# Two-layer cross-attention over 16 batches: rows of maxima sent from another queue, and the order of the work written anew

**Profiler page.** One profiled execution on the slowest core, in us unless ns is written; L12 is line 12 of the kernel. 1 busy time (PEld: TensorE's weight loads), 2 busy tenths in 40 slices (PEclk: granted clock), 3 DMA queues, 4 the chain that ended last, 5 costly groups with the idle time before them and its releaser, 6 DMA issues.

```text
span 741.8 us, 11738 instructions
## 1 busy us (share of the span) xinstructions
PE 671.8 (91%) x3658; PEld 465.0 (63%) x3658; DVE 503.5 (68%) x1467; ACT 394.5 (53%) x589; POOL 370.8 (50%) x225
## 2 busy tenths in 40 slices
PE   5899787999999999998998989999999999988765
PEld 2556554777776767675765757677777676644433
DVE  2147677869796878786784858787878778664120
ACT  3222574656666666656563646657575655555101
POOL 1473566465646464745555544647465554454000
PEclk9999898899999999999998999999999999999879
DMA  8492767585858585859385583959584857522400
GB/s 313 189 151 71 127 154 161 125 180 130 216 122 196 141 190 149 194 148 192 110 198 128 135 189 101 185 150 196 149 195 136 194 127 153 105 90 75 159 22 11
DMA packets 60855, 110.49 MB, mean 149 GB/s; under 512 B 11661, under 2 KB 50125, under 8 KB 60026
## 3 DMA queue, kind: packets, MB, share of 16 engines
q1 hardware_dynamic: 60794, 109.76, 61.6%
HBM read 86.79 MB, written 22.52 MB: 147 GB/s over the span
## 4 chain that ended last, share of the span: by engine, by line
PE 61%; DMA 19%; issue 7%; DVE 6%; SPq 4%; POOL 2%; ACT 1%; POOLq 0%; DVEq 0%; ACTq 0%
PE mx_ps L489 8%; PE o_ps L507 8%; PE work L449 7%; PE work L450 7%; PE work L451 7%; DMA qs<-mt_l 6%; PE work L588 5%; DMA r_dr<-rden 4%; PE work L575 4%; DMA late<-r_dr 3%; PE sc_ps L470 2%; PE sc_ps L474 2%; PE sc_ps L475 2%; POOL pr L1395 2%; PE work L654 2%
## 5 line engine op out<-in xcount | busy, mean ns | idle before, releaser
L894 DVE CUSTOM_DVE_ANT_0 mx_ps<-mx_ps,mask_n 100x361 f32<-100x361 f32 x512 | 271.4, 543 | 122.5 <-PE mx_ps L489 119.3
L1395 POOL TENSOR_TENSOR pr<-pr,mask_t 128x800 f32<-128x800 f32 x128 | 249.6, 1962 | 160.0 <-ACT pr L1155 159.8
L489 PE MATMUL mx_ps<-ks,qs 96*100 96x362 f32 x512 | 183.1, 375 | 14.9 <-DVE mx L894 8.8
L1155 ACT ACTIVATE pr<-sc_ps 128x800 f32<-128x800 f32 x128 | 106.9, 835 | 107.6 <-PE sc_ps L475 57.5
L1164 ACT ACTIVATE pr<-pr 128x1200 f32<-128x1200 f32 x128 | 153.7, 1204 | 14.5 <-POOL pr L1395 10.1
L489 PEld LDWEIGHTS mx_ps<-ks,qs 96*100 96x100 f32 x512 | 86.6, 170 | 46.8 <-issue 15.2
L878 DVE TENSOR_TENSOR pr<-sc_ps,mask_t 128x400 f32<-128x400 f32 x128 | 73.2, 572 | 14.2 <-PE sc_ps L470 9.2
L507 PE MATMUL o_ps<-pr,va 128*32 128x400 f32 (+1 forms) x768 | 77.7, 541 | 1.8 <-ACT pr L1164 1.8
L894 DVE DVE_READ_ACCUMULATOR2_ANT mx<- 100x1 f32 x512 | 72.8, 142 | 0.0
L470 PE MATMUL sc_ps<-qs,ks 98*128 98x400 f32 x128 | 57.7, 451 | 15.5 <-DMA qs<-mt_l 15.5
L588 PE MATMUL work<-n_w,late 128*100 128x512 f32 x128 | 65.8, 607 | 1.5 <-ACT late L1262 1.4
(11 more groups left out here) (121 smaller groups left out, 1134.3 us busy)
## 6 DMA issues: line engine op xcount, KB each, us to landing
qs<-q_dr SPq DMA_DIRECT2D x128, 100.0 KB, 4.7
late<-in_ctx SPq DMA_DIRECT2D x16, 768.0 KB, 4.5
cT<-in_ctxT SPq DMA_DIRECT2D x16, 724.0 KB, 6.0
ks<-k_dr SPq DMA_DIRECT2D x128, 90.5 KB, 4.3
late<-in_ctxT SPq DMA_DIRECT2D x16, 724.0 KB, 5.7
o_dr<-o_s SPq DMA_DIRECT2D x32, 200.0 KB, 3.2
xT<-in_xT SPq DMA_DIRECT2D x16, 200.0 KB, 3.0
q_dr<-q_h SPq DMA_DIRECT2D x16, 200.0 KB, 2.0
```

The source lines that it names most:

```text
L489: nc.tensor.matmul(mx_ps[0:L, n % 2, 0:SP2], qs[p][0:TERMS, g, L * j:L * (j + 1)], ks[p][0:TERMS, g, 0:SP2], start=True, stop=True).then_i ...
L894: V.tensor_tensor_reduce(out=src, in0=src, in1=mask_n[p][:, :], scale=1.0, scalar=-3.0e38, op0=ALU.add, op1=ALU.max, accum_out=mx[p][:, n: ...
L1155: A.activation(pr[:, g % 4, 1:3, :], sc_ps[:, 1:3, 0:JL], ACT.Copy).then_inc(sc_cp, 1)
L1395: G.tensor_tensor(t, t, mask_t[p][:, 1:3, :].unsqueeze(2).to_broadcast([P, 2, J, L]), ALU.add).then_inc(sc_pool, 1)
```

**Starting point.**

- time, median of 2: 744.89 us
- time of the profiled execution: 743.71 us
- its span, mean granted TensorE clock: 741.8 us, 0.963
- busy: TensorE, its weight loads, VectorE, ScalarE, GpSimd: 671.8, 465.0, 503.5, 394.5, 370.8 us
- TensorE busy in 0 to 149 us / 149 to 617 us / 617 to 742 us: 123.2 / 452.6 / 96.0 us
- DMA packets of the one hardware queue: 60,794, 109.76 MB, 61.6% of 16 engines' span
- chain that ended last: PE 61%, DMA 19%, issue 7%, DVE 6%, SyncE's queue 4%

**Task.**

```python
q = x @ Wq + bq;  k = c @ Wk + bk;  v = c @ Wv + bv
scores = einsum("bkgld,bksd->bkgls", q, k) * scale + mask
attn = softmax(scores)
out = einsum("bkgls,bksd->bkgld", attn, v) @ Wo + bo
x1 = layernorm(out + x) * gamma + beta
# second layer, one head of width 512
s1 = (x1 @ w_q.T) @ (c @ w_k.T).T / sqrt(512)
result = x1 + alpha * (softmax(s1) @ (c @ w_v.T)) @ w_o.T
```

**Change tried.**

- The two DMAs of each row of maxima (`maxima_in`) are issued by ScalarE, on its own DMA queue, instead of by SyncE. They stand in ScalarE's list behind other work of it.
- Batches 4 to 12 run in a loop, with a new list of calls for each engine. The same pieces are done as before; pieces of TensorE's work stand in another order, and SyncE's loads too: `ctx_in` now stands just ahead of the first stacks of the next batch.
- Batches 0 to 3 and 13 to 15 have lists written out one call after the other. In the first of them, the folds of the second layer's weights are cut into pieces of 2 matmuls or so, and stand between heads and projections.
- The semaphores of the stacks are split by parity, and the wait of a PSUM bank is set by who used it last in TensorE's own order, instead of by a table.

VectorE's and GpSimd's lists change in the same manner and are not shown. The diff, cut to its core (SyncE's loop, TensorE's start, loop and end, ScalarE's loop, in this order):

```diff
 
     return (8 * b - 8 * par + 16) * dmas
-
-
-def run_steps(body):
-
-    for i in range(STEPS[0], STEPS[1]):
-        body(i, i % 2)
...
-        st_in = [sem(f"st_in{h}") for h in range(2)]
+        st_in = [[sem(f"st_in{h}{p}") for p in range(2)] for h in range(2)]
...
-                def bank(w, piece):
-                    name, count = emptied(w, piece, i)
-                    wait(pe, bank_read.get(name), count)
-                    return work[:, w, :]
...
+            def bank(w, reader, count):
+                if read_by[w]:
+                    pe.wait_ge(*read_by[w])
+                read_by[w] = (reader, count)
+                return work[:, w, :]
+
...
-                def maxima_in(off, half):
-                    if not has(i, off):
-                        return
-                    b, p = i + off, (par + off) % 2
-                    wait(sp, mh_ok[half], b + 1)
-                    wait(sp, ml_ok[half], b + 1)
-                    for row, t in ((TERMS, mt_h[half]), (TERMS + 1, mt_l[half])):
-                        dst = qs[p][row:row + 1, 4 * half:4 * half + 4, :].bitcast(F32).rearrange(
-                            "p g (j l) -> p (g j) l", j=J)
-                        sp.dma_start(dst, t[:, :].bitcast(F32)).then_inc(m_in[half], 16)
...
+            def maxima_in(b, half):
+                p = b % 2
+                wait(act, mh_ok[half], b + 1)
+                wait(act, ml_ok[half], b + 1)
+                for row, t in ((TERMS, mt_h[half]), (TERMS + 1, mt_l[half])):
+                    dst = qs[p][row:row + 1, 4 * half:4 * half + 4, :].bitcast(F32).rearrange(
+                        "p g (j l) -> p (g j) l", j=J)
+                    act.dma_start(dst, t[:, :].bitcast(F32)).then_inc(m_in[half], 16)
...
+            for i in range(4, 13):
+                rows_out(i - 2, 1)
+                sums_in(i - 2)
+                stacks_in(i, 1, 0, 2)
+                reciprocals_out(i - 2)
+                mask_turned_in(i)
+                residual_in(i - 2)
+                mask_in(i + 1)
+                rows_in(i - 2)
+                reciprocals_in(i - 2)
+                stacks_in(i, 1, 2, 4)
+                x_turned_in(i + 2)
+                ctx_turned_in(i + 2)
+                rows_out(i - 1, 0)
+                queries_out(i + 1)
+                late_keys_in(i - 2)
+                result_out(i - 3)
+                keys_out(i + 1)
+                ctx_in(i - 2)
+                stacks_in(i + 1, 0, 0, 2)
+                stacks_in(i + 1, 0, 2, 4)
...
+            fold_m(0, 0, 4)
+            fold_m(1, 0, 4)
+            fold_m(2, 0, 4)
+            fold_m(3, 0, 1)
+            q_part(0, 0, 4)
+            fold_m(3, 1, 2)
+            turn_q(0)
+            fold_m(3, 2, 4)
+            k_part(0, 0, 3)
+            bias_row(0, 1)
+            k_part(0, 3, 4)
+            bias_row(1, 3)
+            v_part(0, 0, 1)
+            bias_row(3, 4)
+            v_part(0, 1, 2)
+            bias_row(4, 5)
+            v_part(0, 2, 4)
+            fold_n(0, 0, 1)
+            turn_v(0)
...
+            q_part(1, 2, 3)
+            fold_n(1, 1, 3)
+            heads(0, 0, 1)
+            fold_n(1, 3, 4)
+            heads(0, 1, 2)
+            q_part(1, 3, 4)
+            heads(0, 2, 3)
+            fold_n(2, 0, 1)
+            heads(0, 3, 4)
+            fold_n(2, 1, 2)
+            heads(0, 4, 5)
+            fold_n(2, 2, 3)
+            heads(0, 5, 7)
...
+            heads(0, 15, 16)
+            fold_n(3, 2, 3)
+            heads(0, 16, 18)
+            fold_n(3, 3, 4)
+            heads(0, 18, 19)
+            v_part(1, 0, 1)
+            heads(0, 19, 20)
+            turn_maxima(0, 0)
+            heads(0, 20, 22)
+            v_part(1, 1, 2)
+            heads(0, 22, 24)
+            v_part(1, 2, 3)
+            heads(0, 24, 26)
+            scores(0, 0, 1, 3)
+            heads(0, 26, 28)
+            scores(0, 0, 0, 1)
...
+            for i in range(4, 13):
+                y_part(i - 2, 1, 2)
+                scores(i - 1, 7, 0, 1)
+                heads(i, 21, 22)
+                y_part(i - 2, 2, 3)
+                heads(i, 22, 23)
+                y_part(i - 2, 3, 4)
+                scores(i, 0, 1, 3)
+                scores(i, 0, 0, 1)
+                heads(i, 23, 25)
+                values(i - 1, 1)
+                v_part(i + 1, 0, 1)
+                heads(i, 25, 26)
+                v_part(i + 1, 1, 2)
+                scores(i, 1, 1, 3)
+                v_part(i + 1, 2, 3)
+                turn_x1(i - 2)
+                heads(i, 26, 27)
+                v_part(i + 1, 3, 4)
...
+                heads(i, 29, 30)
+                xm_part(i - 2, 1, 2)
+                heads(i, 30, 31)
+                xm_part(i - 2, 2, 3)
+                heads(i, 31, 32)
+                xm_part(i - 2, 3, 4)
+                scores(i, 2, 0, 1)
...
+                scores(i, 3, 1, 3)
+                heads(i + 1, 0, 2)
+                turn_xm(i - 2)
+                turn_v(i + 1)
+                scores(i, 3, 0, 1)
...
+                heads(i + 1, 16, 17)
+                d_part(i - 2, 3, 4)
+                k_part(i + 2, 1, 2)
+                scores(i, 6, 0, 1)
+                scores(i, 7, 1, 3)
+                heads(i + 1, 17, 18)
+                turn_maxima(i + 1, 0)
+                k_part(i + 2, 2, 3)
+                heads(i + 1, 18, 19)
+                k_part(i + 2, 3, 4)
+                heads(i + 1, 19, 20)
+                y_part(i - 1, 0, 1)
+                heads(i + 1, 20, 21)
...
+            scores(15, 7, 1, 3)
+            y_part(14, 0, 1)
+            scores(15, 7, 0, 1)
+            y_part(14, 1, 4)
+            values(15, 1)
+            turn_x1(14)
+            xm_part(14, 0, 4)
+            turn_xm(14)
+            s1_part(14, 0, 4)
+            turn_p1(14)
+            cx_part(14, 0, 4)
+            d_part(14, 0, 4)
+            y_part(15, 0, 4)
+            turn_x1(15)
+            xm_part(15, 0, 4)
+            turn_xm(15)
+            s1_part(15, 0, 4)
+            turn_p1(15)
+            cx_part(15, 0, 4)
+            d_part(15, 0, 4)
...
+            for i in range(4, 13):
+                probabilities(i - 1, 7)
+                copy_scores(i, 0)
+                output(i - 1, 1)
+                copy_scores(i, 1)
+                x1_high(i - 2)
+                v_cols(i + 1)
+                x_high(i + 2)
+                copy_scores(i, 2)
+                probabilities(i, 0)
+                probabilities(i, 1)
+                xm_row(i - 2)
+                maxima_high(i, 1)
+                copy_scores(i, 3)
+                xm_turned(i - 2)
+                v_rows(i + 1)
+                probabilities(i, 2)
+                probabilities(i, 3)
+                maxima_in(i, 1)
+                c_high(i + 2)
+                p1_exp(i - 2)
+                p1_turned(i - 2)
+                copy_scores(i, 4)
+                output(i, 0)
+                cx_turned(i - 2)
+                copy_scores(i, 5)
+                q_high(i + 2)
+                o_high(i - 1)
+                probabilities(i, 4)
+                copy_scores(i, 6)
+                probabilities(i, 5)
+                maxima_high(i + 1, 0)
+                copy_scores(i, 7)
+                k_high(i + 2)
```

More of the change, by code:

```diff
@@ L23 @@
 TERMS, ROWS = 96, 98
[L24 to L54, removed]
 def wait(eng, sem, value):
@@ new lines, in _ @@
+            scores(0, 1, 0, 1)
+            heads(0, 30, 32)
+            scores(0, 2, 1, 3)
+            turn_maxima(0, 1)
+            scores(0, 2, 0, 1)
+            turn_v(1)
+            heads(1, 0, 1)
+            scores(0, 3, 1, 3)
+            heads(1, 1, 2)
+            scores(0, 3, 0, 1)
+            heads(1, 2, 3)
+            q_part(2, 0, 1)
+            heads(1, 3, 5)
+            q_part(2, 1, 2)
+            heads(1, 5, 6)
+            q_part(2, 2, 3)
+            heads(1, 6, 7)
+            q_part(2, 3, 4)
@@ new lines, in _ @@
+            scores(0, 4, 0, 1)
+            heads(1, 7, 9)
+            values(0, 0)
+            scores(0, 4, 1, 3)
+            heads(1, 9, 10)
+            turn_q(2)
+            heads(1, 10, 11)
+            scores(0, 5, 0, 3)
+            heads(1, 11, 13)
+            k_part(2, 0, 1)
+            scores(0, 6, 1, 3)
+            heads(1, 13, 14)
+            k_part(2, 1, 2)
+            heads(1, 14, 15)
+            k_part(2, 2, 3)
+            heads(1, 15, 16)
+            k_part(2, 3, 4)
@@ new lines, in _ @@
+            heads(1, 27, 29)
+            scores(1, 1, 1, 3)
+            scores(1, 1, 0, 1)
+            heads(1, 29, 31)
+            scores(1, 2, 1, 3)
+            heads(1, 31, 32)
+            scores(1, 2, 0, 1)
+            scores(1, 3, 1, 3)
+            turn_maxima(1, 1)
+            heads(2, 0, 3)
+            scores(1, 3, 0, 1)
+            heads(2, 3, 4)
+            turn_v(2)
+            heads(2, 4, 7)
+            q_part(3, 0, 1)
+            heads(2, 7, 8)
+            q_part(3, 1, 2)
```

(318 more changed lines are left out.)

2721 lines of the change are left out of this document (1612 added, 1109 removed).

**Predicted.** TensorE was taken to bound the kernel in the middle, so gains lay in its idle time, the clock and both ends. 745 - 12 (middle) - 6 (start) - 1 (end) = 726 us, 710 to 743 in 8 of 10 cases.

**Outcome.** Run time went up by 2.5%.

The changed kernel takes 765.74 us, the median of 11 runs (755.34 to 770.52), against 745.65 us for the kernel before (10 runs, 734.95 to 754.29): the ratio is 1.0248, 95% interval 1.0175 to 1.032. It is slower, not faster; whether by more than 2% the interval leaves open. The executions of one kernel spread over 2 to 3% here. Ratios with their intervals go by the fast executions of each kernel alone (within 1.5% of its fastest), so medians over all of them stand beside the ratios. The kernel before had medians of 745.65, 748.83, 749.51 and 747.3 us in the four sets. The profiled execution of the changed kernel is a quick one: it took 756.08 us, its span is 754.3 us at a mean granted clock of 0.948 (before: 741.8 us, 0.963).

A forecast was written before the change was run, and what follows sets the result against it.

The forecast's parts named there:

- The waits for the rows of maxima: In the middle, scores waiting for their DMA were the main part of TensorE's idle time: 15.5 us in 10 places.
- ScalarE's own queue lets these small rows pass the loads: In the middle, ScalarE issuing the rows of maxima avoids large loads of the same queue; 12 of 22 us taken.
- The sum: Whole kernel: 745 us less 12 for the middle, 6 for the start and 1 for the last stretch gives 726 us.
- The start: First 149 us: own orders that put folds between heads should give back about 6 us.
- The end: 617 to 742 us: batches 14 and 15 still pass the second layer one after the other; 1 us of gain taken.
- The way to the other side: ScalarE issues late behind the key copy, scores wait 1.5 us in 9 steps, clock falls: 768 us; over 2% slower 0.05.
- the amount of one step's work stays: In the middle, one step's TensorE work, 38.51 of 39 us busy at clock 1.00, is left alone by the change.

**Why the prediction was wrong.**

The prediction had 726 us, 710 to 743, and the kernel takes 766 us against 746 us: slower by 2.5%, where a gain of some 19 us was forecast.

**The main cause.** The new orders make the kernel slower, and not the queue: with the new orders and the rows of maxima issued by SyncE as before it took 764.06 us (4 runs, 752.11 to 769.63). The largest term is the return of the reciprocals in the loop. SyncE's new list issues two masks, the residual and the rows, 691 KB within 2.4 us, between the reciprocals' way out and their return. VectorE waits for the return in front of the next maxima (12.5 us, up to 4.3 us at a time, where it was 1.7 us), TensorE's heads wait for the maxima (8.4 us in the middle, where that wait was absent), and the granted clock falls to the lower level of 1.2 GHz for stretches of 3.4 us or more after that. Issuing the return and the rows first, and changing nothing else, brought 765.74 down to 750.65 us: 15 us of the 20.

It is the fit of the lists that was lost, and not the speed of the return. The kernel before had 672 KB between way out and return too, and VectorE was ready for the return 10.3 us or more after the reciprocals. In the new loop it is ready after 9.3 to 9.4 us, and the return, where it is waited for, lets it go on after 9.6 to 11.0 us; with the return issued first it goes on after 9.2 us, without a wait. Nor does the list cost this everywhere: the same loop between the old start and the old end took 742.49 us, less than the 747.3 us of the kernel before, though VectorE waits 7.8 us for the return in it (at most 1.7 us at a time). The 15 us are its price behind the new start, and why that start matters is not shown.

The second term is the written-out end: put alone into the kernel before, it made 754.68 out of 747.3 us, 7 us. With the return issued first, 3 us of loss against the kernel before are left by the medians, which is about what 7 us for the end less 5 us for the loop come to. The parts were measured in different surroundings and with spreads of 1 to 2%, so this agreement is no proof of the split.

**The waits for the rows of maxima were read rightly, and what would end them was not.** I had them as the main idle time in the middle, to be won by a queue of their own. (The 15.5 us that I took are those of the whole span; 11.4 us of them lie in the middle.) They did fall, from 11.4 to 1.0 us there. But the queue did not do it. With ScalarE's queue alone, orders as before, the kernel took 855.32 us, and with the issue moved straight behind the activation 792.38 us; the rows then landed 7.45 us after an issue at 0.1 us from being ready, and 4.8 us from SyncE's queue. What ended the waits is order: with SyncE's queue and the new orders TensorE does not wait for these rows in the middle at all. The new loop issues `in_ctx` (768 KB) 13 us ahead of the second half of the rows and not 2 us, and lets `values` and a transpose go ahead of the scores that need them; how much each of the two does was not tried. On SyncE's queue, under the new orders, the rows landed 2.9 us after their issue, and on ScalarE's 3.1 us.

**"ScalarE's own queue lets these small rows pass the loads" is the step that failed first.** Nothing in the profile showed a second queue at work, so this was an assumption. On that queue, with the orders as before, the rows took 7.45 us to land, and 4.8 us on the shared one. The Trainium skill bears on it: "DMA: Bandwidth & Descriptors", section Queues, rings and completion order, says that the two issuing engines' queues are rings on the same 16 DMA engines, that each engine takes turns between them by packets, and that the semaphore's increment lands only after earlier writes of that engine, across its queues. By the turns alone, a quicker landing could have been hoped for. The traces do not speak against the last point, but do not single it out: with the issue straight behind the activation, the second half of the rows of batch 5 was issued 1.0 us ahead of the first stack and landed 1.0 us behind it (295.3 and 294.4 us). The other half of the matter is SyncE: a wait in its in-order list had kept the loads behind the rows, and the move took that gate away. That reading fits the order of the issues, and fits that under the new orders the rows landed alike on both queues (2.9 and 3.1 us); no run put the gate back alone.

**The sum had no term for new waits.** I priced what the old waits would give back, 12 us in the middle, and left the place of every other load as if it were free. The diff showed the four loads between `reciprocals_out` and `reciprocals_in`; the time that the return has left could have been read before: some 11 us from the reciprocals to `normalize` (10.3 to 11.3 us in six of ten steps of the profile before), with waits of up to 0.9 us, hence little slack. A list that comes to `normalize` 1 us sooner waits. What it costs by the medians is the 15 us above.

**The start gave nothing, where 6 us were forecast.** The first maximum of batch 4 came at 189.7 us and not at 187.7 us, at a granted clock of 0.91 against 0.94. TensorE idles 24.8 us in it and not 26.3 us. Idle time was indeed filled, and the clock took it back. The new start was not run alone with SyncE's queue, so its own price stays open, and also why the loop behind it loses more by the return.

**The end lost 12 us in the profile, and 7 us by the medians when put alone into the kernel before, where 1 us of gain was forecast.** I looked only at the second layer of batches 14 and 15 one after the other, and that is nearly unchanged: from the start of the last exponential to the end it takes 63.1 us and took 61.5 us. The loss comes earlier, between the first maximum of batch 13 and that exponential (146.0 us against 135.5 us). In it, the second half of the rows of batch 13 took 7.3 us to land, and the step of batch 14 took 46.2 us at a clock of 0.89. With the new end alone, on SyncE's queue, this stretch is 141.6 us. VectorE's waits for the reciprocals' return grew in the end too, from 2.8 to 13.0 us; the end kept its list when the return was issued first in the loop. Which of its calls costs the time was not tried.

**The way to the other side was right in time and wrong in cause.** I named 768 us, by an issue that ScalarE reaches late. It is reached late, by 2.2 us for the second halves, but TensorE waits only 1.0 us for these rows in the middle, and the kernel without the late issue took 764.06 us.

**That the amount of one step's work stays was right.** A step without waits takes 37.4 to 37.6 us in the new loop, and the one step without waits of the kernel before takes 37.4 us too; its other undisturbed steps have 0.3 to 0.7 us of idle time and take 37.9 to 38.4 us. Where the new loop stands alone between the old start and end, the middle takes 350.9 us and not 357.1 us, with 9.5 us of idle time against 12.1 us and a clock of 1.00 against 0.98.

**What to carry to other kernels.**

Before a load is put on a queue of its own, ask what its place in the old list kept behind it: a wait in an in-order list of DMA issues also orders the transfers, and here a second queue did not carry a small transfer past the large ones under way. When a list of loads is put in a new order, take each round trip through DRAM, read from the trace how long it takes and how soon the new list comes to the instruction that waits for it, and look at what is issued in between; here some 670 to 690 KB stood ahead of the return in both kernels, and with the consumer 1 us sooner and behind the new start, moving the return ahead of them was worth 15 us. Where two changes are made together, run each alone, here the queue with the old orders and the new orders with the old queue: undoing parts of a change beside an ingredient that harms only the old parts gives answers that mislead.

**What the runs showed of the hardware that was not expected.**

- A transfer of 6.2 KB took 7.45 us on a queue that held nothing but these rows, while the other queue had loads under way; between such loads it took 1.8 us. On the shared queue, ahead of the same loads, it took 4.8 us. Being alone in a queue was worth nothing.
- A short stall of TensorE can cost more than itself. In the kernel with the new orders on SyncE's queue, steps with 1.7 us of idle time took 41.0 to 41.5 us where full ones took 37.4 to 37.8 us: in each of them the clock was at 1.2 GHz for 3.4 us. Other steps with the same 1.7 us of idle time kept the full clock and took 39.4 us.
- The same program spread over 2% (755.34 to 770.52 us in 11 runs), by how many steps fall into that pattern in one execution, as far as the profiles show it: the middle took 355.5, 362.9 and 366.1 us in three kernels with the same start and loop.
